# Gated linear attention: the gate scan one step later, a third x buffer, and decays spread over channels by a matmul instead of a DMA round trip

### Which function is being tuned?

```python
q = feature_map((x @ Wq.T) * SCALE)        # elu + 1
k = feature_map(x @ Wk.T)
v = x @ Wv.T
gate = sigmoid(x @ Wg.T + bg)              # one number for each token and head
def step(S, inp):
    q_t, k_t, v_t, g_t = inp
    S = g_t[:, :, None, None] * S + k_t[..., :, None] * v_t[..., None, :]
    y_t = einsum('bhi,bhij->bhj', q_t, S)
    return (S, y_t)
...
x = layernorm(x + ys @ Wo.T)
```

### Which lines change?

- VectorE scans the gates of chunk T in step 4T - 3 instead of 4T - 4, and scans those of chunk 0 too. The writing of the gates to DRAM moves with it.
- x has three buffers; a load is issued at the end of step 4(T - 3) + 3 and waits for the reading of chunk T - 3.
- `ed` and `ebc` go. A matmul with a 0/1 matrix `rep`, loaded at the start (512 KB), puts the decays of each channel into the second half of `bK`; VectorE multiplies q by it out of PSUM and copies the last column into `dec`, from which ScalarE builds the diagonal for the state's update.
- At the start VectorE clears `zeros` and `zero` first, five warm-up matmuls instead of eight run, and the first decay scan comes between phi(1) and phi(2).

```diff
-        xt = [sb(f"xt{p}", [P, G, B * P]) for p in range(2)]
+        xt = [sb(f"xt{p}", [P, G, B * P]) for p in range(3)]
...
                 def load_x(T):
-                    if T >= 2:
-                        sp.wait_ge(v_ready, 4 * (T - 1))
-                        sp.wait_ge(z_ready, T - 1)
+                    if T >= 3:
+                        sp.wait_ge(v_ready, 4 * (T - 2))
+                        sp.wait_ge(z_ready, T - 2)
...
                 for n in range(0, NT):
-                    if n % 4 == 0 and n // 4 + 1 < NC:
-                        gates_out(n // 4 + 1)
-                        decays_out(n // 4 + 1)
                     if n + 2 < NT:
                         gates_in(n + 2)
-                    if 4 <= n + 2 < NT:
-                        decays_in(n + 2)
-                    if n % 4 == 2 and n // 4 + 2 < NC:
-                        load_x(n // 4 + 2)
+                    if n % 4 == 1 and n // 4 + 1 < NC:
+                        gates_out(n // 4 + 1)
+                    if n == 0:
+                        load_x(2)
+                    if n % 4 == 3 and n // 4 + 3 < NC:
+                        load_x(n // 4 + 3)
...
+                def decays(j):
+                    T, b = divmod(j, 4)
+                    if not tile(j):
+                        return
+                    pe.wait_ge(e_done, T + 1)
+                    pe.wait_ge(kw_done, min(j, KEPT))
+                    state_read(pe, min(j - 2, KEPT - 1))
+                    for g in range(G):
+                        mm = pe.matmul(bK[:, HALF + g * P:HALF + (g + 1) * P], rep[:, b, g, :], ET[T % 2][:, :], start=True, stop=True)
+                    mm.then_inc(er_ready, 1)
...
                 for n in range(FIRST, LAST):
                     Q = n + 5
                     if tile(n + 1):
                         scores(n + 1)
+                    if tile(n - 3):
+                        decays(n + 1)
                     if tile(n - 1):
                         project_out(n - 1)
...
                 def decayed_q(j):
                     T, b = divmod(j, 4)
-                    v.wait_ge(eb_in[j % 4], 32 * (j // 4))
+                    v.wait_ge(er_ready, j - 3)
+                    v.wait_ge(o_ready, j - 1)
                     v.wait_ge(phi_done, 4 * T + 2)
                     v.wait_ge(y_ready, j - 1)
-                    v.tensor_tensor(qE[j % 2][:, :, :], ebc[j % 4][:, :, :], qk[T % 2][:, 0, :, b * P:(b + 1) * P], ALU.mult).then_inc(qe_done, 1)
+                    v.tensor_tensor(qE[j % 2][:, :, :], bK[:, HALF:HALF + D].rearrange("p (g t) -> p g t", g=G),
+                                    qk[T % 2][:, 0, :, b * P:(b + 1) * P], ALU.mult).then_inc(qe_done, 1)
+                    if j >= 6:
+                        v.wait_ge(dg_done, 2 * min(j - 5, KEPT - 4))
+                    v.tensor_copy(dec[j % 2][:, :], bK[:, HALF + P - 1:HALF + D:P]).then_inc(dec_done, 1)
...
-                    if n >= 0 and n % 4 == 0 and n // 4 + 1 < NC:
+                    if n >= 0 and n % 4 == 1 and n // 4 + 1 < NC:
                         gate_decay(n // 4 + 1)
```

More of the change, by code:

```diff
@@ L89, in build_attention @@
         hmask, blk = sb("hmask", [P, 2]), sb("blk", [P, G, 32])
+        rep = sb("rep", [P, B, G, P])
         ident16 = sb("ident16", [P, H * P])
         zeros = sb("zeros", [P, P])
-        xt = [sb(f"xt{p}", [P, G, B * P]) for p in range(2)]
+        xt = [sb(f"xt{p}", [P, G, B * P]) for p in range(3)]
         gT = [sb(f"gT{p}", [P, P]) for p in range(2)]
@@ L106, in build_attention @@
         qE = [sb(f"qE{p}", [P, G, P]) for p in range(2)]
-        ebc = [sb(f"ebc{p}", [P, G, P]) for p in range(4)]
+        dec = [sb(f"dec{p}", [P, G]) for p in range(2)]
         eye32, dg = sb("eye32", [P, 32]), [sb(f"dg{p}", [P, G, 32]) for p in range(2)]
@@ L124, in build_attention @@
             sem(k) for k in ("init", "wg_in", "wqk_in", "wv_in", "wo_in", "cst_in", "x_in", "ex_in"))
-        xt_in, gb_in = [sem("xt_in0"), sem("xt_in1")], [sem("gb_in0"), sem("gb_in1")]
-        gd_out, ed_out = sem("gd_out"), sem("ed_out")
-        eb_in = [sem(f"eb_in{p}") for p in range(4)]
+        xt_in, gb_in = [sem(f"xt_in{p}") for p in range(3)], [sem("gb_in0"), sem("gb_in1")]
+        gd_out = sem("gd_out")
         qk_ready, qk_read, phi_done = sem("qk_ready"), sem("qk_read"), sem("phi_done")
         z_ready, sig_done, e_done, gz_done = sem("z_ready"), sem("sig_done"), sem("e_done"), sem("gz_done")
-        v_ready, v_read, qe_done, qm_done = (sem(k) for k in ("v_ready", "v_read", "qe_done", "qm_done"))
+        v_ready, v_read, er_ready, dec_done, qe_done, qm_done = (
+            sem(k) for k in ("v_ready", "v_read", "er_ready", "dec_done", "qe_done", "qm_done"))
         s_ready, d_done, a_done, kt_ready, kw_done = (sem(k) for k in ("s_ready", "d_done", "a_done", "kt_ready", "kw_done"))
@@ L159, in load_x @@
                 def load_x(T):
-                    if T >= 2:
-                        sp.wait_ge(v_ready, 4 * (T - 1))
-                        sp.wait_ge(z_ready, T - 1)
-                    sp.dma_start(xt[T % 2][:, :, :], io["xTt"][T]).then_inc(xt_in[T % 2], 16)
+                    if T >= 3:
+                        sp.wait_ge(v_ready, 4 * (T - 2))
+                        sp.wait_ge(z_ready, T - 2)
+                    sp.dma_start(xt[T % 3][:, :, :], io["xTt"][T]).then_inc(xt_in[T % 3], 16)
                 load_x(0)
@@ L169, in _ @@
                 sp.dma_start(hmask[:, :], io["hmask"]).then_inc(cst_in, 16)
+                sp.dma_start(rep[:, :, :, :], io["rep"]).then_inc(cst_in, 16)
                 sp.dma_start(blk[:, :, :], io["blk"]).then_inc(cst_in, 16)
@@ L177, in gates_out @@
                         sp.dma_start(mem["gd"][T, b], gT[T % 2][32 * b:32 * b + H, :]).then_inc(gd_out, 16)
[L179 to L192, removed]
                 def gates_in(j):
@@ L241, in project @@
                     if o == 0:
-                        pe.wait_ge(xt_in[T % 2], 16 * (T // 2 + 1))
+                        pe.wait_ge(xt_in[T % 3], 16 * (T // 3 + 1))
                     if Q == 0:
@@ L249, in project @@
                     for g in range(G):
-                        mm = pe.matmul(projected(Q), Wqk[:, g, o * P:(o + 1) * P], xt[T % 2][:, g, :], start=(g == 0), stop=(g == G - 1))
+                        mm = pe.matmul(projected(Q), Wqk[:, g, o * P:(o + 1) * P], xt[T % 3][:, g, :], start=(g == 0), stop=(g == G - 1))
                     mm.then_inc(qk_ready, 1)
                 def gates(T):
-                    pe.wait_ge(xt_in[T % 2], 16 * (T // 2 + 1))
+                    pe.wait_ge(xt_in[T % 3], 16 * (T // 3 + 1))
                     if T == 0:
@@ L258, in gates @@
                         for g in range(G):
-                            mm = pe.matmul(bY[32 * b:32 * b + 32, Z0:Z0 + P], WgT[:, g, :], xt[T % 2][:, g, b * P:(b + 1) * P],
+                            mm = pe.matmul(bY[32 * b:32 * b + 32, Z0:Z0 + P], WgT[:, g, :], xt[T % 3][:, g, b * P:(b + 1) * P],
                                            start=(g == 0), stop=(g == G - 1))
@@ L271, in values @@
                     for g in range(G):
-                        mm = pe.matmul(bV[:, 0:D], xt[T % 2][:, g, b * P:(b + 1) * P], Wv[:, g, :], start=(g == 0), stop=(g == G - 1))
+                        mm = pe.matmul(bV[:, 0:D], xt[T % 3][:, g, b * P:(b + 1) * P], Wv[:, g, :], start=(g == 0), stop=(g == G - 1))
                     mm.then_inc(v_ready, 1)
+                def decays(j):
[8 more added lines that the diff above has]
+                    mm.then_inc(er_ready, 1)
                 def project_out(j):
@@ L280, in project_out @@
                     pe.wait_ge(kw_done, min(j + 2, KEPT))
+                    if j >= KEPT:
+                        pe.wait_ge(dec_done, min(j + 2, NT) - 4)
                     if j > KEPT:
@@ L333, in update @@
                 def update(j):
+                    if j >= 3:
+                        pe.wait_ge(dec_done, j - 2)
                     pe.wait_ge(kw_done, j + 1)
@@ L354, in turn_k @@
                     if j == 0:
-                        pe.wait_ge(cst_in, 64)
+                        pe.wait_ge(cst_in, 80)
                     if j >= 1:
                         pe.wait_ge(kw_done, j)
+                    if j >= 4:
+                        pe.wait_ge(dec_done, j - 3)
                     for g in range(G):
@@ L360, in turn_k @@
                     mm.then_inc(kt_ready, 1)
+                pe.wait_ge(init, 2)
+                for _ in range(5):
+                    pe.matmul(bV[:, 0:D], zeros[:, :], zero[:, :], start=True, stop=True)
                 pe.wait_ge(init, 3)
-                for _ in range(8):
-                    pe.matmul(bV[:, 0:D], zeros[:, :], zero[:, :], start=True, stop=True)
                 for n in range(FIRST, LAST):
@@ L441, in decay_matrix @@
                 def decay_matrix(j):
-                    act.wait_ge(eb_in[j % 4], 32 * (j // 4))
+                    act.wait_ge(dec_done, j - 3)
```

(26 more changed lines are left out.)

### Where does the old version spend its time?

The page is one execution under the profiler, slowest core; times in us unless marked ns, Lnnn a source line. Parts: engine busy times, 40 slices in busy tenths (PEclk is TensorE's granted clock), DMA queues, the critical chain, the costliest instruction groups (busy, mean ns, idle before and its releaser), DMA issues. The chain is left out here.

```text
span 1456.9 us, 22495 instructions
## 1 busy us (share of the span) xinstructions
PE 1357.9 (93%) x7690; PEld 861.7 (59%) x7691; DVE 790.0 (54%) x1539; ACT 582.5 (40%) x1280; POOL 299.8 (21%) x345
## 2 busy tenths in 40 slices
PE   7888999889999999999999997889999999899996
PEld 4555666665555566666666664446665564577774
DVE  4887888866443122222222222467778656676764
ACT  5466666752110122222222221144443532566665
POOL 1133333311673000000000001622220000234343
PEclk9898999979999999999999999899999999999998
DMA  4654555729221011111111112313110000000001
GB/s 143 210 191 167 194 194 195 236 72 347 104 101 50 22 47 47 43 43 47 47 43 43 45 48 62 109 36 98 29 30 0 1 0 12 0 1 16 29 16 58
DMA packets 76741, 115.83 MB, mean 80 GB/s; under 512 B 10032, under 2 KB 62576, under 8 KB 72560
## 3 DMA queue, kind: packets, MB, share of 16 engines
q1 hardware_dynamic: 70096, 97.89, 20.3%
q0 software_dynamic: 6144, 16.79, 3.6%
q10 hardware_dynamic: 416, 0.03, 0.0%
HBM read 82.86 MB, written 31.82 MB: 79 GB/s over the span
## 5 line engine op out<-in xcount | busy, mean ns | idle before, releaser
L1698 POOL DMA_INDIRECT m_got<-outs,slot x64 | 61.2, 956 | 562.1 <-DMA outs<-XT 454.1
L1103 DVE TENSOR_TENSOR ro_h<-ro_bB,ro_sl 128x512 f32<-128x512 f32 x71 | 49.1, 692 | 220.3 <-PE ro_bB L1052 220.3
L548 DVE TENSOR_TENSOR_SCAN a_dcy<-a_gbc,a_ident 128x2048 f32<-128x2048 f32 x32 | 141.6, 4425 | 4.6 <-DMA a_gbc<-gd 0.9
L2054 POOL TENSOR_TENSOR q_hr<-q_hf,q_hr 128x512 fp32r<-128x512 f32 x64 | 83.5, 1315 | 287.6 <-ACT q_hr L1895 287.6
L1047 PE MATMUL ro_bA<-Win,ro_xT 128*128 x284 | 136.4, 603 | 0.8 <-ACT ro_xT L1074 0.6
L1059 PE MATMUL ro_bO<-Wout,ro_hT 128*128 x568 | 134.3, 379 | 0.9 <-DVE ro_hT L1096 0.9
L1059 PEld LDWEIGHTS ro_bO<-Wout,ro_hT 128*128 128x128 f32 x568 | 107.8, 190 | 45.6 <-issue 34.6
L1052 PE MATMUL ro_bB<-Wsw,ro_xT 128*128 x284 | 134.7, 597 | 0.0
L1083 ACT ACTIVATE XT<-ro_bO 128x256 f32<-128x256 f32 x71 | 27.3, 384 | 204.9 <-PE ro_bO L1059 204.9
L1096 DVE COPY ro_hT<-ro_bH 128x512 f32<-128x512 f32 x71 | 49.1, 692 | 101.3 <-PE ro_bH L1032 101.3
L1052 PEld LDWEIGHTS ro_bB<-Wsw,ro_xT 128*128 128x128 f32 x284 | 54.6, 192 | 69.0 <-issue 69.0
(11 more groups left out here) (270 smaller groups left out, 2519.1 us busy)
## 6 DMA issues: line engine op xcount, KB each, us to landing
a_gbc<-gd SPq DMA_DIRECT2D x32, 1024.0 KB, 5.7
rows<-a_zero SPq DMA_DIRECT2D x8, 1152.0 KB, 8.9
XT<-rows SPq DMA_DIRECT2D x71, 128.0 KB, 2.0
outs<-XT SPq DMA_DIRECT2D x71, 128.0 KB, 1.7
a_xt<-in_xTt SPq DMA_DIRECT2D x8, 512.0 KB, 3.8
X<-in_x SPq DMA_DIRECT2D x8, 512.0 KB, 7.5
Win<-in_w_in SPq DMA_DIRECT2D x8, 512.0 KB, 10.5
Wsw<-in_w_sw SPq DMA_DIRECT2D x8, 512.0 KB, 10.4
```

Source lines behind the costliest of these rows:

```text
L548: v.tensor_tensor_scan(dcy[:, :], gbc[j % 2][:, :], ident16[:, :], 0.0, ALU.mult, ALU.add).then_inc(d_done, 1)
L1698: pool.indirect_dma_start(out=got[q % 2][k][:, t, :], out_offset=None, in_=mem["outs"], in_offset=bass.IndirectOffsetOnAxis(ap=slot[:, k, ...
L2054: pool.tensor_tensor(hr[:, 1, f % 4, :], hf[f % 2][:, :], hr[:, 0, f % 4, :], ALU.subtract).then_inc(hl_done, 1)
```

### How long did it take before?

| | us |
|---|---|
| median of 3 runs | 1451.2 |
| lowest and highest | 1449.83 and 1459.67 |
| the profiled execution's own time | 1458.73 |
| its span | 1456.9 |
| first and last start of the decay scan (128 x 2048), 32 of them | 19.8 and 305.6 |
| 80 to 120 us: TensorE, VectorE, ScalarE busy | 35.00, 34.84, 25.93 of 40 |
| 120 to 160 us: TensorE, VectorE, ScalarE busy | 35.48, 29.89, 24.22 of 40 |
| granted clock in these two | 0.96 and 0.87 |

### What was predicted before the run?

TensorE was taken to set the pace at 7.95 us an ordinary step; 19 us gained in 23 steps, 2 less in the first chunks, 2 more at the start, 2 taken off: 17 us, so 1434 us, range 1421 to 1447.

### What happened to the run time?

New time over old: 0.9883, so faster.

| | before | after |
|---|---|---|
| median of 4 runs, us | 1452.48 | 1437.46 |
| lowest and highest | 1449.83 and 1459.67 | 1435.5 and 1438.87 |
| the profiled execution's own time | 1458.73 | 1435.5 |
| its span | 1456.9 | 1433.7 |
| start of the last of 32 decay scans | 305.62 | 285.39 |

The ratio is 0.9883, with a 95% interval of 0.9855 to 0.9911: 15 us faster by the medians, 17 by the ratio. One step of the former took 16.50 us where its like took 12; that single step holds about 4.4 of the 20.2 us by which the last scan starts earlier. The rest, 15.8 us, is close to the gain of the medians, so nearly all of it lies in the attention.

The account below looks back on a forecast made before the run.

Parts of the forecast that it names:

- two waits in every fourth step: Attention steps: TensorE waits for x, 5.3 us in five; VectorE for the sigmoid, 23.2 us in six; the change removes both.
- the new start: Kernel start: 2 us more, because phi(2) and phi(3) now wait behind a scan.
- The round trip through DRAM: DMA of the decays: not waited for, so its removal brings nothing by itself.
- its replacement: Matmul on TensorE: four passes over 128 columns per tile, about 0.5 us a step, making 7.95 into 8.45 us.
- The term that failed: Gate scan on VectorE, every fourth step: finds a sigmoid a step old; no time of its own was charged.
- The 23 steps: Attention steps taking 217.3 us before: 23 x 8.45 + 6 x 0.6 = 198 us, 19 less.
- the gate matmuls: TensorE in every fourth step: some 0.6 us more, counted six times in the 23 steps.
- the first chunks: Before the 23 steps: about 2 us less.
- took off 2: Gain cut by 2 us: the profiled run was slower than the median and held one wait of 7.9 us.
- The strongest way to the other side: Matmul in a bank five operations share: new waits of 1.2 us over 28 steps lose 34 us, giving 1468 us.

### Why was the prediction right, and where a term failed?

The kernel became 15 us faster (1452.5 to 1437.5 us, ratio 0.9883, interval 0.9855 to 0.9911); 1434 us was forecast, with a range of 1421 to 1447.

**The main cause: VectorE no longer waits for the sigmoid of the gates.** The forecast named two waits in every fourth step, TensorE's for x (5.3 us in all) and VectorE's for the sigmoid (23.2 us in six chunks), which held up the update of the state and the weighing of k, and through them TensorE (waits of before, 60 to 280 us):

```profile
PE a_bK L284 <- DVE a_kw L565: 13.1, 6, 2.4
```

With the gate scan one step later alone, x still late and the decays still through DRAM, VectorE does not wait for the sigmoid, TensorE waits 4.2 us there instead of 13.1, and the kernel took 1437.3 us (ratio 0.9893, interval 0.9877 to 0.9910): as much as the whole gain. The third x buffer alone gave 3 us (1449.6 us, ratio 0.9979, interval 0.9966 to 0.9992). On top of the later scan it gave, together with the new start, some 6 us more (1431.1 us), which the matmul took back.

**What the forecast did not see: TensorE's clock.** The rows are stretches of 23 steps of before, the gate scan later alone, all but the matmul, the matmul alone, and the whole change (behind the stretch its length, then TensorE's busy time; the granted clock is third from the end):

```profile
66.04:283.34 217.30, 197.97 (x2720) 132.33 (x2720) 183.35 (x172) 144.63 (x424) 66.35 (x105) 0.94 0.57 192
59.13:262.53 203.40, 188.46 (x2735) 126.51 (x2728) 189.26 (x174) 145.36 (x428) 66.89 (x106) 0.99 0.60 204
59.69:257.15 197.46, 186.67 (x2735) 125.84 (x2728) 188.66 (x174) 145.25 (x428) 66.85 (x106) 1.00 0.61 206
66.47:278.49 212.02, 196.76 (x2812) 136.44 (x2812) 185.16 (x195) 145.01 (x426) 65.75 (x105) 0.99 0.53 181
60.20:262.93 202.73, 195.71 (x2828) 136.20 (x2820) 191.09 (x197) 145.55 (x428) 66.33 (x106) 1.00 0.53 184
```

TensorE was idle for 19.3 us before, for 14.9 with the later scan alone and for 7.0 after. But its work also ran faster: without the matmul it takes 186.7 us at a granted clock of 1.00, and it took 198.0 before, at 0.94. In the trace of before the clock fell seven times to 0.50, the lower of its two levels (1.2 and 2.4 GHz), each time right after a wait of TensorE of 2.1 to 2.4 us: once for x, six times for the weighing of k that stands behind the sigmoid. The one for x (timeline, then the stretch that follows):

```profile
131.77 1.10 PE L259 MATMUL a_bY<-a_xt,a_WgT 128*32 128x128 f32 x16 [2.36 <-DMA a_xt<-in_xTt]
```

```profile
132.00:136.00 4.00, 4.00 (x60) 3.08 (x56) 3.41 (x5) 0.00 (x0) 1.96 (x8) 0.50 0.94 328
```

After the change its longest wait in these steps is 0.8 us and the clock does not fall. So in this pair of traces the shorter waits are worth 12.3 us and the clock some 11, against 9.0 us of added matmul work: 14.6 us in all. The profiled execution of before was slower than its median, so the usual share of the clock is probably smaller; no run separates it. That the waits cause the falls is not shown either: with the matmul alone six waits of 2.1 to 2.3 us were followed by one fall.

**The round trip through DRAM was free, its replacement is not: right in kind, too large in its sum.** The forecast said that the removal of the DMA brings nothing and the matmul costs 0.5 us on the engine that sets the pace. A step of TensorE grew from 7.95 to 8.39 us, so 0.44. With the decays left on the DMA and all else changed the kernel took 1431.1 us (ratio 0.9849), some 5 us less than the whole change, and no engine waited for that DMA between 60 and 280 us. With the matmul alone it took 1455.7 us, 2.5 more than before. But a chunk of four steps pays 0.94 us for it, not 4 x 0.44 = 1.76: without the matmul TensorE waits for VectorE's weighings of scores and k for 10.6 us in 23 steps, with it for 7.0. VectorE, busy 37.5 of 40 us, is nearly as full as TensorE, and part of what is added to one of them falls into its waits for the other: here TensorE's busy time grew by 9.0 us and its idle time fell by 3.8.

**The term that failed: the gate scan in its new place was counted as free.** The forecast let the gate scan find a sigmoid that is a step old and gave the scan no time of its own. The sigmoid is ready, but GpSimd adds up phi at just that moment, and the scan takes 1.34 us instead of 0.42. The scan, the update, the weighing of k and TensorE's next matmul follow one another, so TensorE waits 0.75 us. The 23 steps were to take 198 us and took 202.7. With the phi beside the scan cut to 4 of 512 columns the scan took 0.41 us and the same 23 steps 198.1 us; the kernel took 1432.0 us. That this meets the forecast's 198 so closely is partly luck: the forecast counted the gate matmuls six times where 23 steps hold five, and charged the matmul in full.

**What made up for it: the first chunk.** The forecast gave 2 us to the first chunks and charged 2 us to the new start, nothing on balance. In the trace the sixth decay scan starts at 60.2 us instead of 66.0, 5.8 us earlier; the waits for the sigmoid sat in this chunk too, and with the later scan alone it started at 59.1. The new start itself looks like a small loss, in one execution each: with it and without the matmul that scan started at 59.7 us. The first decay scan comes 4.0 us earlier, at 15.5 us, than the 19.5 with the later scan alone, but two phi sums and the first weighing now stand behind it.

So the total owes something to luck. From trace to trace the kernel gained 23.2 us: 14.6 in the 23 steps (19 forecast), 5.8 before them and 2.8 behind them (nothing forecast for either). The two profiled executions lie 8.2 us further apart than the medians, for which the forecast took off 2. These misses nearly cancel: 17 us were forecast, 15 measured.

**The strongest way to the other side did not happen.** New waits in the shared bank were to cost 1.2 us a step. TensorE's only wait for the new copy of the decays between 60 and 280 us is one of 0.5 us.

### What carries over to other kernels?

An engine that waits holds up all that stands behind the wait in its own program, as VectorE did here for 23.2 us, so ask of each wait whether what stands behind it needs it; here one step of delay for a scan that nobody needed yet was worth as much as the whole change. Read the granted clock beside the busy times, or a slow clock passes for work. When two engines are almost equally full, part of an addition to one goes into the waits it already has for the other, here 3.8 of 9.0 us; and leave a DMA alone that no one waits for. And before moving an instruction of VectorE, look at what GpSimd does in the new place.

### What did the runs show that was not expected?

VectorE and GpSimd stretched each other's instructions, and the profile books it as busy time, not as a wait. In five runs every gate scan (two operands in SBUF) that began within GpSimd's sum ended 0.27 to 0.29 us after it, wherever it had begun: 1.34 us long when it began 0.21 us into the sum, 0.63 when it began 0.92 us into it. It took 0.41 us when the sum was cut short. The weighing of the scores, which reads one operand from PSUM, runs beside a whole such sum and both keep their usual lengths, 2.34 and 1.27 us. It works the other way too: a multiplication of GpSimd that begins just behind a decay scan lasts until that scan ends (timeline of the kernel after, VectorE and GpSimd):

```profile
116.96 2.34 DVE L563 TENSOR_TENSOR a_A<-a_bS,a_dcy 128x1024 f32<-128x1024 f32 x2
117.42 1.27 POOL L638 TENSOR_TENSOR a_qk<-a_eb,a_rb 128x512 f32<-128x512 f32 x1 [7.41 <-ACT a_eb L418]
...
120.45 0.20 POOL L656 TENSOR_TENSOR a_na<-a_rstd 128x4 f32<-128x4 f32 x1
120.59 4.42 DVE L554 TENSOR_TENSOR_SCAN a_dcy<-a_gbc,a_ident 128x2048 f32<-128x2048 f32 x1
120.72 4.28 POOL L657 TENSOR_TENSOR a_na<-a_na,a_nt 128x4 f32<-128x4 f32 x1
```

The Trainium skill, page "SBUF — State Buffer", section "SBUF: two separate sides", says that an instruction of VectorE with two SBUF inputs and one of GpSimd that reads SBUF share a pair of ports as an "exclusive lock", taken by the one that starts first for its whole instruction. The traces agree: 4.28 us instead of 0.20 on one side, 1.34 instead of 0.42 on the other.
